# A graph-network kernel: each gated round as one stage, the updates of four node blocks placed between the blocks of the matrix pass

**Profiler page.** One profiled execution on the slowest core, in us unless ns is written; L12 is line 12 of the kernel. 1 busy time (PEld: TensorE's weight loads), 2 busy tenths in 40 slices (PEclk: granted clock), 3 DMA queues, 4 the chain that ended last, 5 costly groups with the idle time before them and its releaser, 6 DMA issues. The chain is left out here.

```text
span 6649.2 us, 116495 instructions
## 1 busy us (share of the span) xinstructions
PE 3712.5 (56%) x27862; PEld 2888.6 (43%) x27863; DVE 4112.3 (62%) x11121; ACT 1237.5 (19%) x3929; POOL 3583.9 (54%) x3398
## 2 busy tenths in 40 slices
PE   4377777777787777800066875544322222127686
PEld 3234555555555555500055875544322222127474
DVE  8888877777777777779123777766544444221303
ACT  0023444444444444400000000000000000000101
POOL 0036777777777777600501777777777777620000
PEclk5599888888888878755587555555555555569898
DMA  0001121211112121166165444433332223238190
GB/s 24 2 20 47 51 62 51 61 52 55 58 51 62 51 61 52 50 225 259 35 288 208 103 96 99 100 85 85 74 70 65 65 62 67 50 141 345 65 409 10
DMA packets 459609, 634.35 MB, mean 95 GB/s; under 512 B 342019, under 2 KB 397479, under 8 KB 426087
## 3 DMA queue, kind: packets, MB, share of 16 engines
q1 hardware_dynamic: 347202, 493.86, 22.3%
q0 software_dynamic: 106624, 86.11, 6.3%
q10 hardware_dynamic: 5670, 53.26, 2.2%
HBM read 420.15 MB, written 212.81 MB: 95 GB/s over the span
## 5 line engine op out<-in xcount | busy, mean ns | idle before, releaser
L414 POOL DMA_INDIRECT sorted_rows<-rows,place_i x1568 | 1797.5, 1146 | 815.9 <-issue 463.7
L1349 POOL DMA_INDIRECT gathered_rows<-feature_table,gather_index x1568 | 1579.3, 1007 | 501.5 <-issue 463.0
L1435 PE MATMUL block_total<-attr_half,block_hot 128*128 128x65 f32 x4048 | 876.2, 418 | 320.0 <-DMA attr_half<-in_edge_attr_dram 312.7
L1435 PEld LDWEIGHTS block_total<-attr_half,block_hot 128*128 128x128 f32 x4048 | 867.2, 332 | 329.0 <-issue 309.7
L595 PE MATMUL part<-high,low 128*128 x3520 | 906.0, 387 | 124.7 <-DVE high L466 115.1
L466 DVE TENSOR_TENSOR high<-iota_g,window_keys 128x1568 f16 x880 | 850.5, 967 | 0.4
L580 PE MATMUL count_rows<-counts,lo_rows_f 128*128 128x49 f32 x3136 | 724.9, 323 | 0.0
L1393 DVE TENSOR_SCALAR block_hot<-iota_f,block_keys 128x128 f32<-128x128 f32 x2024 | 502.4, 302 | 183.7 <-PE block_total L1435 65.2
L580 PEld LDWEIGHTS count_rows<-counts,lo_rows_f 128*128 128x128 f32 x3136 | 585.5, 233 | 24.8 <-issue 19.7
L595 PEld LDWEIGHTS part<-high,low 128*128 x3520 | 378.1, 107 | 482.8 <-issue 344.1
L1404 DVE TENSOR_TENSOR_SCAN gathered_rows<-same_src,sum_carry,gathered_rows 128x32 f32<-128x32 f32 x3136 | 578.2, 264 | 6.2
(11 more groups left out here) (352 smaller groups left out, 5522.5 us busy)
## 6 DMA issues: line engine op xcount, KB each, us to landing
piece_round<-slabs SPq DMA_DIRECT2D x98, 1568.0 KB, 23.0
slabs<-slab SPq DMA_DIRECT2D x49, 1568.0 KB
piece_conv<-slabs SPq DMA_DIRECT2D x49, 1568.0 KB, 23.0
attr_half<-in_edge_attr_dram SPq DMA_DIRECT2D x184, 352.0 KB
scanned<-scan_out ACTq DMA_DIRECT2D x8, 6272.0 KB, 30.4
scanned<-gathered_rows SPq DMA_DIRECT2D x49, 1024.0 KB, 5.1
scan_rows<-sorted_rows SPq DMA_DIRECT2D x8, 3430.0 KB, 30.3
sorted_rows<-rows,place_i POOLq DMA_INDIRECT x1568
```

Source lines behind the costliest of these rows:

```text
L414: pool.indirect_dma_start(sorted_rows[:, :], bass.IndirectOffsetOnAxis(ap=place_i[:, h, u:u + 1], axis=0), rows[:, h, u, :], None).then_in ...
L1349: pool.indirect_dma_start(got[b][:, j, :], None, table[:, :], bass.IndirectOffsetOnAxis(ap=index[b][:, j:j + 1], axis=0)).then_inc(gathere ...
L1435: nc.tensor.matmul(total[b][:, :], hot[:, j, :], attr[j // HALF][:, j % HALF, :], start=False, stop=True, skip_group_check=True).then_inc( ...
```

**Timings so far.**

| | us |
|---|---|
| median of 3 runs | 6668.84 (6654.18 to 6673.85) |
| the profiled execution | 6651.2 |
| its span, first to last instruction | 6649.2 |
| round 0: first slab load issued to last update | 5932.15 to 6277.91 |
| round 1: first slab load issued to last update | 6289.92 to 6635.32 |
| matrix pass of one round (stretch) | 193 |
| update of one round (stretch) | 153 to 155 |
| mean granted clock of PE, whole span | 0.690 |

**Reference program.**

```python
h = maximum(layernorm(x), 0)
hv = h
for t in range(2):
    msg_in = concatenate([hv[dst], hv[src], edge_attr_64], axis=1)
    e_act = msg_in @ w_msg[t].T + b_msg[t]
    a = segment_sum(e_act, dst, num_segments=6250)
    gi = a @ w_ih[t].T + b_ih[t];  gh = hv @ w_hh[t].T + b_hh[t]
    i_r, i_z, i_n = split(gi, 3);  h_r, h_z, h_n = split(gh, 3)
    r = sigmoid(i_r + h_r);  z = sigmoid(i_z + h_z)
    n = tanh(i_n + r * h_n)
    hv = (1 - z) * n + z * hv
x = x + hv
```

**Patch.**

`sum_over_sources` and `gated_update` of a gated round become one function, `gated_round`, with one program block. (The convolution layer keeps `sum_over_sources` as it was.) It walks 57 steps. In step n PE makes the sums of block n, if n is under 49, and then one part of the update of group c, where (c, part) = divmod(n - 4, 4): part 0 is `turn(c)`, part 1 the summed messages (`activations`), parts 2 and 3 the gates of the group's two pairs. ACT and DVE follow the same steps. DVE's `scale(c)` stands at the end of step 4c + 3, once the sums of the group's four blocks are made. The loops of the matrix pass are written out. The rings shrink: five piece buffers for seven, two sum banks for seven, two gate banks for four, two `halves` for seven, and `sums` holds two groups of four blocks, not all 49.

```diff
-def gated_update(nc, g, t, h, sums, w_ds, we, w_in, w_hid):
+def gated_round(nc, g, t, slabs, parts, h, w_ds, we, w_in, w_hid):
+    RINGS = 5
+        piece = [s.sb(f"piece{k}", [P, HI, P], BF16) for k in range(RINGS)]
+        halves = s.sb("two_halves", [P, 2, PART], F32)
+        sums = s.sb("gated_sums", [P, 2, 4, D + 1], F32)
+        bank = [s.ps(f"sum_bank{k}", [P, PART]) for k in range(2)]
-        gates = [s.ps(f"ps_gates{k}", [P, 2, 4 * D]) for k in range(4)]
+        gates = [s.ps(f"ps_gates{k}", [P, 2, 4 * D]) for k in range(2)]
+        STEPS = 4 * CH + 5
+        def place(n):
+            return divmod(n - 4, 4)
+        @block.sync
+            for n in range(NB):
+                if n >= RINGS:
+                    sp.wait_ge(block_ready, n - RINGS + 1)
+                sp.dma_start(piece[n % RINGS][:, :, :].rearrange("p a b -> p (a b)"),
+                             slabs[n, :, :]).then_inc(piece_in[n % RINGS], 16)
         @block.tensor
+            def block_sum(n):
+                pe.wait_ge(piece_in[n % RINGS], 16 * (n // RINGS + 1))
+                if n >= 2:
+                    pe.wait_ge(copied, n - 1)
+                for hb in range(HI):
+                    last = nc.tensor.matmul(bank[n % 2][:, :], piece[n % RINGS][:, hb, :], parts[:, hb, :],
+                                            start=hb == 0, stop=hb == HI - 1)
+                last.then_inc(block_ready, 1)
...
+            def pair_gates(c, p):
                 pe.wait_ge(sum_copied, c + 1)
...
+                if p >= 2:
+                    pe.wait_ge(pre_ready, p - 1)
...
+            for n in range(STEPS):
+                if n < NB:
+                    block_sum(n)
+                c, part = place(n)
+                if not 0 <= c < CH:
+                    continue
+                if part == 0:
+                    turn(c)
+                elif part == 1:
+                    activations(c)
+                elif 2 * c + part - 2 < PAIRS:
+                    pair_gates(c, 2 * c + part - 2)
         @block.scalar
+            for n in range(STEPS):
+                if n < NB:
+                    halves_of(n)
+                c, part = place(n)
+                if part == 0 and 1 <= c <= CH and 2 * c - 1 < PAIRS:
+                    tanh(2 * c - 1)
+                if not 0 <= c < CH:
+                    continue
+                p = 2 * c + part - 2
+                if part == 0:
+                    copy(c)
+                elif part == 2:
                     gate(p)
+                elif part == 3:
+                    if p < PAIRS:
+                        gate(p)
+                    tanh(p - 1)
         @block.vector
+            for n in range(STEPS):
+                if n < NB:
+                    add(n)
+                c, part = place(n)
+                if part == 0 and 1 <= c <= CH and 2 * c - 1 < PAIRS:
+                    update(2 * c - 1)
+                if 0 <= c < CH:
+                    p = 2 * c + part - 2
+                    if part == 0:
+                        copy(c)
+                    elif part == 1:
+                        sum_copy(c)
+                    elif part == 2:
+                        before_tanh(p)
+                    else:
+                        if p < PAIRS:
+                            before_tanh(p)
                         update(p - 1)
+                if n % 4 == 3 and n < NB or n == NB - 1:
+                    scale(n // 4)
...
         for t in range(2):
-            with Scope(nc, f"_round{t}") as s:
-                sums = s.sb("gated_sums", [P, NB * (D + 1)], F32)
-                sum_over_sources(nc, f"_round{t}", slabs, parts, sums)
-                gated_update(nc, g, t, h, sums, *weights[t])
+            gated_round(nc, g, t, slabs, parts, h, *weights[t])
```

More of the change, by code:

```diff
@@ L1619, in gated_update @@
         ps_a = s.ps("ps_at", [P, 512])
-        gates = [s.ps(f"ps_gates{k}", [P, 2, 4 * D]) for k in range(4)]
+        gates = [s.ps(f"ps_gates{k}", [P, 2, 4 * D]) for k in range(2)]
+        piece_in = [s.sem(f"piece_in{k}") for k in range(RINGS)]
+        block_ready = s.sem("block_ready")
+        copied = s.sem("copied")
+        added = s.sem("added")
         scaled_ready = s.sem("scaled_ready")
@@ L1658, in turn, with activations @@
                 last.then_inc(turned_ready, 1)
[L1660 to L1664, removed]
+            def activations(c):
                 n = blocks(c) * P
@@ L1672, in _, with halves_of @@
                                  ).then_inc(sum_ready, 1)
+            def pair_gates(c, p):
                 pe.wait_ge(sum_copied, c + 1)
[L1674 to L1683, removed]
+                if p >= 2:
+                    pe.wait_ge(pre_ready, p - 1)
+                for k in range(paired(p)):
+                    col = (2 * (p % 2) + k) * P
+                    nc.tensor.matmul(gates[p % 2][:, k, :], ht[:, c % 2, col:col + P], w_hid[:, :], start=True,
+                                     stop=True)
+                    last = nc.tensor.matmul(gates[p % 2][:, k, 0:3 * D], at[:, c % 2, col:col + P], w_in[:, :],
+                                            start=False, stop=True, skip_group_check=True)
+                last.then_inc(gates_ready, 1)
+            pe.wait_ge(ones_ready, 1)
+            for n in range(STEPS):
[10 more added lines that the diff above has]
+                    pair_gates(c, 2 * c + part - 2)
         @block.scalar
         def _(act):
+            def halves_of(n):
+                act.wait_ge(block_ready, n + 1)
+                if n >= 2:
+                    act.wait_ge(added, n - 1)
+                nc.scalar.copy(halves[:, n % 2, :], bank[n % 2][:, :]).then_inc(copied, 1)
             def copy(c):
@@ L1691, in copy @@
                     act.wait_ge(gates_ready, 2 * c - 2)
-                for out, bank, rows in ((ht, ps_h, D), (et, ps_e, D + 1)):
-                    last = nc.scalar.copy(out[0:rows, c % 2, 0:n * P].rearrange("p (a b) -> p a b", b=P), bank[:, 0:n, :])
+                for out, ps, rows in ((ht, ps_h, D), (et, ps_e, D + 1)):
+                    last = nc.scalar.copy(out[0:rows, c % 2, 0:n * P].rearrange("p (a b) -> p a b", b=P), ps[:, 0:n, :])
                 last.then_inc(copied_act, 1)
@@ L1741, in copy, with sum_copy @@
                                       ).then_inc(copied_dve, 1)
+            def sum_copy(c):
+                dve.wait_ge(sum_ready, c + 1)
+                if c >= 2:
+                    dve.wait_ge(gates_ready, 2 * c - 2)
+                n = blocks(c) * P
+                nc.vector.tensor_copy(at[:, c % 2, 0:n], ps_a[:, 0:n]).then_inc(sum_copied, 1)
             def before_tanh(p):
```

48 lines of the change are left out of this document (15 added, 33 removed).

**Forecast.** Slab loads bound the pass and engines waiting for each other the update; merged, PE would be the bound. Lead 22.7, stream 200.2 and tail 15.8 make 238.7 us a round, saving 213.8: 6668.8 to 6455 us, range 6428 to 6520.

**After the run.** New time over old: 0.9676, so faster.

The changed kernel takes 6445.85 us (median, 6443.47 to 6446.70) where the kernel before takes 6661.51 us (6649.39 to 6673.85) beside it: a ratio of 0.9676, 95% interval 0.9655 to 0.9696. The profiled execution took 6443.47 us, its span is 6441.6 us. The forecast was 6455 us, from 6428 to 6520.

What follows compares the result with a forecast made beforehand.

Steps and rivals of the forecast that it cites:

- Lead: Start of a round, first load to block 4, no update yet, at the pace of the loads: 22.7 us.
- Stream: From block 4 to the turn of group 11, PE never waits: 45 blocks, eleven groups, one turn, 200.2 us.
- Tail: End of a round, rest of groups 11 and 12 with no block to cover it, as before: 15.8 us.
- Round: One whole gated round, lead plus stream plus tail: 238.7 us; 213.8 us saved over both rounds.
- (a): PE's wait at `turn(c)` for `scale(c)`: 2.66 us chain hidden by a 2.89 us block; 0, at most 38 us a round.
- (b): PE's waits before messages for PSUM copies and before gates for `sum_copy`, each hidden by a block: 0.
- (c): Block n's wait for the copy of block n - 2, with two sum banks: 0.
- (d): Blocks' wait for slab loads with five piece buffers: 17.8 us of PE time against 6.9 us to land; 0.
- (e): Code fetches of the written-out pass in the stream: taken as 0, at most 31 us a round.
- (f): DVE and ACT carry both stages' work, 77 and 42 us in 239 us, not near the bound: 0.
- The clock: PE over a round runs at 2.4 GHz; the sign was a granted clock of 0.95 or more.
- The rivals: In the rounds: handoffs show, 6532 us, chance 0.12; no overlap, 6669, 0.03; clock stays at 1.2 GHz, 6856, 0.05.

Runs made afterwards that it cites:

- the second version: Changed kernel plus slabs asked for ahead, GpSimd splitting `h` into a second buffer, and no split between rounds: 6427.16 us, again 6422.12 us.

**Why the prediction was right, step by step.**

**Lead.** 22.7 us predicted, 22.8 measured (5940.11 to 5962.87).

**Stream.** 200.2 us predicted, from block 4 to the end of the turn of group 11; 200.0 measured (5962.87 to 6162.88). The group of 17.8 us came out at 17.80, and the run without loads and that with more transposes show the reason that was given for it: PE alone sets it.

**Tail.** 15.8 us predicted. From the end of the turn of group 11 to the last update it was 15.2. The prediction thought that its piece began with a turn that the stream had counted already. It did not: the kernel before turns group c + 1 ahead of group c's products, and the row at 6619.50 is the turn of group 12, one block and three transposes, as the rows behind it in the trace of the kernel before show:

```profile
6619.64 0.27 PE L1655 MATMUL ps_et_round<-ident,attr_sum 128*65 128x128 f32 x1
6619.75 0.27 PE L1657 MATMUL ps_ct_round<-ident,scaled_h_round 128*128 128x128 f32 x1
6619.86 1.02 PE L1670 MATMUL ps_at_round<-gru_ct_round,w_ds 128*128 128x512 f32 x2
```

So the piece is the tail as it now is, and nothing was counted twice.

**Round.** 238.7 us predicted, 238.0 measured; 213.8 us saved in sum, 215.2 measured. The parts come out one by one, so the sum is not right by errors that cancel.

**(a)** was the closest term and is shown: 2.66 us of chain against a block of 2.89 left 0.2 us by the prediction and 0.15 in the trace, 0.1 by the run with the longer chain; without the block the wait is 2.63 us, and with 1.3 us more in the chain it shows at once. There was some luck in it: the 2.66 us start with the sigmoid, and the sigmoid starts 0.20 us behind the block that covers the chain (5980.88 against 5980.68), which the prediction left out. With that, 0.03 us would have been left; but the chain ran a little shorter, 2.54 us to the end of `scale`. The upper price, 38 us a round, was too low: it counted the wait at its own length, and the run with the turn ahead of its block cost 49.7 us, 42 of them in the groups, since the clock falls behind some of the waits.

**(b)** and **(c)** at nothing: no such wait of PE is left in the stream; those of (b), at most 1.1 us, are in the tail, where no block covers them. **(d)** at nothing: no wait for a slab after block 4, and none to speak of with three buffers. The 6.9 us for "a slab on its own" were the first of several loads issued behind one another; with two buffers the median from issue to landing was 7.7. **(e)** at nothing: the code is fetched, 22 instruction packets in place of the 3 of the earlier trace rows, and the stream has no idle time. One idle stretch ends with no semaphore by the profile, the 3.0 us ahead of the last messages in the tail; they start 0.1 us behind DVE's copy that they need (it ends at 6173.54, they start at 6173.64), so I read it as that wait. **(f)** at nothing: DVE is busy 74 and ACT 41 us of 238.

**The clock.** 0.95 or more was asked for; it is 0.97 over a round and 1.00 in the stream.

**The rivals.** The handoffs don't show, the overlap is there in full, and the clock is at 2.4 GHz: none of the three happened. The first was kept out by 0.15 us.

**A miss of no price.** The DMA share was put at 0.77 and is 0.84. Before, the queue's packets took 0.967 x 193 = 186.6 us of the engines' time; now they take 0.834 x 238 = 198.5 us for the same 7056 packets, 6% more. The estimate scaled the loads' time and left out that packets take longer. Why they do was not tried.

**The level.** Against the profiled execution 6437.4 us was predicted and 6443.47 came, 6 us more, which is the 8.0 us of the later start less the 1.4 us that the rounds gained beyond the sum and some tenths around them. Against the median, 6455, it was 9 us less: the medians of before were 6668.84 us at the prediction and 6661.51 beside this run. (The forecast's lower end, 6428, comes to 6430 by its own working: 6455 less twice 5, less 15.)

**What to carry to other kernels.**

Two stages that lean on different engines are worth laying into each other when the sum of the tighter engine's work, read from rows at its full clock, is below the sum of the spans. In this kernel that sum was the time of the stream, because each chain between engines had a piece of that engine's other work beside it that was longer than the chain. Read the chain from the trace and put the longest piece before its end: here 2.66 us under 2.89 was enough, and the same instructions in the other order gave 99 us of 215 back. Ask too whether a chain is one of data or of order alone: `scale(c)` reads only the sums and the `h` of its own group, and waits for the sigmoid because it stands behind `before_tanh` and `update` in DVE's list. Ahead of them it would need no cover; that was not tried. Price a wait on TensorE above its own length: 2.63 us cost 2.83 with the clock up, and 3.8 in the mean with what the clock took. And price a ring of buffers by its cycle, landing and use together shared out over the buffers, and not by one load against its cover.

**What the runs showed of the hardware.**

- Behind four of twelve waits of up to 2.63 us on TensorE the transposes took 0.42 us and the next block began slowly, at a granted clock of 0.93 over the stream; with 22 dummy transposes in the wait they took 0.27 us behind all, at 1.00. In the run with the longer chain, where the turn stands behind a block, waits of 1.1 us left the clock at 1.00. The prediction had expected a wait to cost its length.
- Stretches of 5.24 us with nothing but float32 transposes on TensorE left the granted clock at 1.00, while another float32 stage of this kernel, also always busy, was granted 0.50 over 40 us. What sets the two apart stays open.
- GpSimd's three short instructions per pair (0.29 to 0.56 us each) ran beside VectorE's chain with 0.15 us to spare. One instruction of the chain took 0.51 us in place of 0.42 beside them, and the groups of round 0 took 17.82 us, not 17.80: there is contention, and it cost 0.02 us a group here because most of it was hidden.
- The start of the gated stage scattered by 26 us over the profiles, its length in two profiles of one kernel by 0.9 us (the changed kernel) and 1.4 us (the second version). Differences of 10 us are read from the stage, not from the time.
